# Self-attentions: value products and normalization ahead of the next step's scores

### Which function is being tuned?

```python
# layer 0 (causal)
scores = jnp.einsum('bhqd,bhkd->bhqk', q, k) * scale
mask = jnp.triu(jnp.full((t, t), NEG, jnp.float32), k=1)
attn = jax.nn.softmax(scores + mask, axis=-1)
out = jnp.einsum('bhqk,bhkd->bhqd', attn, v)
...
# layer 1 (no mask)
attn = jax.nn.softmax(jnp.einsum('bhnld,bhnmd->bhnlm', qb, kb), axis=-1)
out = jnp.einsum('bhnlm,bhnmd->bhnld', attn, vb)
```

### Which lines change?

On TensorE the scores of step u + 1 come behind the value products of step u; on ScalarE the exponential moves by one yield; on VectorE `weigh` of step u + 1 comes behind the normalization of step u. The number of yields stays three.

```diff
 TensorE
                     yield
-                    if u + 1 < HT:
-                        scores(n, h, u + 1)
-                    yield
                     if u == 0:
                         for t in range(HT):
                             evacuated(pe, ("v", n, h, t))
...
                         ins.then_inc(ready_of(key), 1)
+                    yield
+                    if u + 1 < HT:
+                        scores(n, h, u + 1)
                     yield
 ScalarE
                     yield
+                    yield
                     if u + 1 < HT:
                         exp(n, h, u + 1)
-                    yield
                     yield
 VectorE
                     yield
-                    if u + 1 < HT:
-                        weigh(n, h, u + 1)
-                    yield
                     inverse = s_sum[:, u % 2, 0:16].rearrange("p (m j r) -> p m j r", m=2, j=2)
...
                             .then_inc(freed_of(("o", n, h, u, m)), 1)
+                    yield
+                    if u + 1 < HT:
+                        weigh(n, h, u + 1)
                     yield
```

### What does the profiler show before the change?

The page is one execution under the profiler, slowest core; times in us unless marked ns, Lnnn a source line. Parts: engine busy times, 40 slices in busy tenths (PEclk is TensorE's granted clock), DMA queues, the critical chain, the costliest instruction groups (busy, mean ns, idle before and its releaser), DMA issues.

```text
span 1384.8 us, 29031 instructions
## 1 busy us (share of the span) xinstructions
PE 1256.5 (91%) x11394; PEld 726.4 (52%) x11502; DVE 861.7 (62%) x2053; ACT 584.0 (42%) x1169; POOL 383.4 (28%) x328
## 2 busy tenths in 40 slices
PE   6878899999999999999988869998899998699998
PEld 3446687788544444444444554444445555465553
DVE  6869999988432222003666684869885565656751
ACT  3547899999432222220323262322222433242520
POOL 3001100000143233222141110532440089994300
PEclk9989999999999999999999999999999998789999
DMA  8214453210344236752113110433540011110001
GB/s 230 68 56 124 121 171 112 85 50 26 62 123 105 76 91 138 221 142 76 46 18 88 37 47 0 110 90 93 142 122 1 0 33 34 61 63 1 1 24 38
DMA packets 73926, 108.30 MB, mean 78 GB/s; under 512 B 14920, under 2 KB 31816, under 8 KB 73800
## 3 DMA queue, kind: packets, MB, share of 16 engines
q1 hardware_dynamic: 49288, 74.73, 17.2%
q0 software_dynamic: 18816, 23.07, 9.6%
q10 hardware_dynamic: 5696, 8.76, 2.0%
HBM read 121.22 MB, written 2.10 MB: 89 GB/s over the span
## 4 chain that ended last, share of the span: by engine, by line
PE 68%; DVE 22%; issue 4%; ACT 4%; DMA 1%; DVEq 0%; POOL 0%; POOLq 0%; ACTq 0%
PE psum L677 41%; PE psum L1029 7%; PE psum L1356 4%; PE psum L686 3%; PE psum L915 2%; DVE stats L2157 2%; DVE big L2373 2%; DVE big L2367 2%; PE psum L1041 2%; PE psum L692 1%; PE psum L890 1%; DVE big L2125 1%; DMA ybuf<-in_ctx_dram 1%; PE psum L1174 1%; PE psum L1087 1%
## 5 line engine op out<-in xcount | busy, mean ns | idle before, releaser
L677 PE MATMUL psum<-y_mem,ring_hi 128*128 128x512 bf16 x867 | 266.3, 387 | 11.5 <-DVE y_mem L2095 4.1
L3158 POOL TENSOR_TENSOR ring_lo<-stage,ring_hi 128x512 bf16<-128x512 f32 x128 | 150.3, 1198 | 192.6 <-DMA ring_hi<-in_L_xattn_Wff_dram 76.0
L677 PE MATMUL psum<-ring_hi,y_mem 128*128 128x512 bf16 x551 | 165.2, 385 | 5.9 <-DVE ring_lo L2715 3.3
L677 PE MATMUL psum<-y_mem,ring_lo 128*128 128x512 bf16 x440 | 169.8, 386 | 0.3
L677 PEld LDWEIGHTS psum<-y_mem,ring_hi 128*128 (+1 forms) x896 | 87.3, 99 | 112.4 <-issue 9.9
L1478 ACT ACTIVATE big<-psum 100x512 bf16<-100x512 f32 (+3 forms) x208 | 109.4, 559 | 26.7 <-PE psum L686 21.0
L677 PE MATMUL psum<-ring_lo,y_mem 128*128 128x512 bf16 x347 | 115.4, 384 | 4.9 <-issue 1.7
L3153 POOL DMA_DIRECT2D ring_hi<-in_L_xattn_Wff_dram x12 | 9.6, 799 | 348.3 <-DVE big L2392 308.5
L2481 DVE TENSOR_TENSOR side<-psum,ybuf 128x512 f32<-128x512 f32 x32 | 22.1, 692 | 117.5 <-ACT ybuf L1723 117.5
L677 PEld LDWEIGHTS psum<-ring_hi,y_mem 128*128 128x128 bf16 x576 | 56.8, 99 | 72.3 <-issue 8.3
L2373 DVE TENSOR_TENSOR big<-psum,big 100x512 bf16<-100x512 f32 x128 | 87.0, 679 | 9.0 <-ACT big L1478 8.4
(11 more groups left out here) (298 smaller groups left out, 2829.0 us busy)
## 6 DMA issues: line engine op xcount, KB each, us to landing
big<-in_ctx_dram SPq DMA_DIRECT2D x64, 200.0 KB
stage<-in_L_xattn_Wff_dram SPq DMA_DIRECT2D x12, 1024.0 KB, 5.4
ybuf<-in_ctx_dram SPq DMA_DIRECT2D x50, 200.0 KB
ring_hi<-in_L_xattn_Wff_dram POOLq DMA_DIRECT2D x12, 512.0 KB, 7.4
ybuf<-in_L_ffn_W_fc_dram ACTq DMA_DIRECT2D x16, 256.0 KB, 3.1
ybuf<-in_L_ffn_W_proj_dram ACTq DMA_DIRECT2D x16, 256.0 KB, 4.5
stage<-in_L_ffn_W_fc_dram SPq DMA_DIRECT2D x4, 1024.0 KB, 5.2
stage<-in_L_ffn_W_proj_dram SPq DMA_DIRECT2D x4, 1024.0 KB, 5.1
```

Of the source, the lines that this page charges most:

```text
L677: ins = pe.matmul(bank, l, r, start=n == 0, stop=n == len(passes) - 1)
L3158: ins = pool.tensor_tensor(lo[:, k], src[:, k], hi[:, k], ALU.subtract)
```

### What were the times without the change?

| what | value |
|---|---|
| time, median of 3 | 1389.11 us (1388.33 to 1390.32) |
| profiled execution, its time and span | 1386.77 us, 1384.8 us |
| TensorE busy | 1256.5 us (91%) |
| VectorE busy | 861.7 us (62%) |
| ScalarE busy | 584.0 us (42%) |
| chain of waits that ended last | PE 68%, DVE 22%, issue 4%, ACT 4% |
| granted TensorE clock, mean | 0.969 |
| f32 transposes (L686), 416 of them | 58.4 us busy, 0.14 us each |

### What did the forecast say?

TensorE sets the pace, so what counts is whether the VectorE and ScalarE chain outlasts its cover. Layer 0 +8.5 us, layer 1 +12 less 6.5 us, sum +14, less 3 us absorbed: 1400 us, range 1391 to 1410.

### Did it help?

The kernel now needs 0.94% more time.

The changed kernel takes 1401.74 us (median of 6, 1397.18 to 1408.12) against 1388.72 us (median of 6, 1386.64 to 1394.63) for the kernel before in the same comparison: +13.0 us, ratio 1.0094, 95% interval 1.0074 to 1.0113. Its runs spread over 11 us, and the profiled execution was the slowest of them, 1408.12 us, with a span of 1406.1 us and a mean granted TensorE clock of 0.958 (0.957 to 0.963 in the six). So the two traces differ by 21.3 us, more than the medians. Of that, 4.2 us stand before the first attention (first scores at 700.7 and 704.9 us) and 5 us between the two attentions (298 and 303 us), where the two kernels are the same; the attentions themselves grew by 14 us, and what follows them is 1.7 us shorter. Totals are read from the medians here, mechanisms from the traces.

A forecast was written before the change was run, and what follows sets the result against it.

The forecast's parts named there:

- Layer 0: waits of +8.5 us: Layer 0 self-attention: TensorE waits for the exponential, 2.2 us at three first-half steps, about 2 us in the second: +8.5 us.
- Layer 1: +12 us of waits, less 6.5 us: Layer 1 self-attention: five or six exponential waits of 2 to 3 us, +12 us; value products' bank waits go, less 6.5 us.
- The 3 us taken off for absorption: Taken off the +14 us sum of both layers: 3 us that later waits on VectorE absorb.

### Why was the prediction right, and where it missed?

**The outcome.** Forecast 1400 us, measured 1401.74 us, 1.0094 times the time before. The main cause is the one forecast: in the new order only one piece of other work lies between the scores and the transposes of the probabilities, and the chain of mask, maximum, subtraction and exponential, 5.2 us from the end of the scores, outlasts it. TensorE waits 17.7 us for the exponential in the whole trace, against 2.6 us before. What shows that the length of this chain is the cause: with the maximum left out (2.6 us from the scores to the exponential's end) the new order took 1378.33 us and the old one 1376.46 us, so that the 13.0 us of difference shrank to 1.9 us with no change in TensorE's order. As this also took 28 us of work off VectorE, it shows the time through VectorE and ScalarE as the cause, and not the waits for the exponential alone: the loss can take another form, as with the scores put right behind the value products and two pieces of work behind them, where those waits fell to 1.2 us and the kernel still took 1400.02 us. That the total came so near the forecast is in part luck, as the terms below show.

**Layer 0: waits of +8.5 us.** The forecast had 2.2 us at each of three steps of the first half and about 2 us in the second. The waits came so, and a little larger: 2.1, 2.1 and 4.0 us in the first half and 1.3 us in the second, 9.5 us that the kernel before had not. But the forecast took them whole as loss, and the new order in layer 0 alone cost 6.1 us. The term that was mis-sized is what the old order had wasted: its transposes of the output waited 1.0, 0.7 and 4.2 us for the normalization, 5.8 us in all, since the exponential stood ahead of ScalarE's part of the next product, and VectorE's in-order queue had its low part ahead of the normalization. The new order gives that back: the first step, from its transposes of the probabilities to the next ones, grew from 13.4 to 14.5 us, by 1.1 us and not by 2.1, and at the third step 4.0 us of the new wait stand against 4.2 us of the old. The last waits of the attention, in which TensorE waits for banks and for the normalization, fell a little too, from 7.4 to 6.4 us, and two small ones (0.9 and 0.6 us) went. So TensorE's idle time in layer 0 rose by only 1.6 us in the two traces, of 5 us that the stretch grew.

**Layer 1: +12 us of waits, less 6.5 us.** The sum was near, +5.5 us against 5.6 us measured with the new order in layer 1 alone, and the 6.5 us of waits of the value products for the subtraction went. The parts were not right, so the sum is luck: the exponential's waits are 5.7 us in six steps, not 12, as each is about 1 us and not 2 to 3. Beside them stand 4.0 us in which the output's transposes wait for the subtraction (in the new bank rotation they take the bank of the first scores) and 4.0 us in which the value products wait for the low part of the probabilities, which in the old order the scores had covered. Both were left out of the forecast.

**The clock.** The forecast had nothing on it. In the two attentions of the traces TensorE's busy time for the same products rose by 7.0 us, as much as its idle time. In layer 0 most of that can't be put down to the change: another execution of the old order there, in the kernel with the new order in layer 1 alone, had 94.7 us at a clock of 0.92, against 92.3 us at 0.96 before and 95.7 us at 0.92 in the changed kernel. In layer 1 the old order had 98.7 us both in the kernel before and with the new order in layer 0 alone, and the new one had 102.3 us in the changed kernel and 103.4 us with the new order in layer 1 alone. There the granted clock was 0.50 from 1214 to 1244 us in the changed kernel:

```profile
1214.00:1244.00 30.00, 20.89 (x384) 16.79 (x378) 22.76 (x51) 8.81 (x13) 29.05 (x22) 0.50 0.15 42
```

Before, the longest such stretch ran from 1206 to 1219.6 us. Ahead of the fall in the changed kernel, from 1206 to 1214 us, TensorE was busy for 4.3 of 8 us. The Trainium skill, in "TensorE: Matmul & The Clock Gate", section "A second HAM failure mode: psum-queue depth-cycling", tells of a kernel that cycles through PSUM banks, where small idle times between groups of matmuls made the clock swing between half and full. The trace agrees in kind: such pauses stand here ahead of the 30 us at 0.50. How much of the 13 us is idle time and how much clock was not settled: filling the waits in layer 1's second half brought the time to 1397.38 us, filling those of both layers left it at 1402.17 us. Both parts hang on the length of the chain: with the maximum left out the two orders were 1.9 us of busy time and 2.1 us of idle time apart in the attentions, where with it they were 7.0 and 7.0.

**A table load.** Also missed, and small. ScalarE in the changed kernel, at the last step of the last attention:

```profile
1250.43 1.28 ACT L1794 ACT_TABLE_LOAD   x1 [3.62 <-DVE o_mem L2614]
1251.73 1.06 ACT L1794 ACTIVATE o_mem<-o_mem 128x1024 f32<-128x1024 f32 x1
1252.80 1.28 ACT L1911 ACT_TABLE_LOAD   x1
```

The exponential moved behind the first GELUs of the next stage (L1911), so its table has to be loaded again, 1.28 us on the path (the transposes wait 1.3 us here), and theirs after it. Before, all exponentials stood ahead of the GELUs, with one load between them. The Trainium skill, in "ScalarE: Activation LUTs", section "What ACT_TABLE_LOAD costs", gives about 1283 ns for a load and about 1380 ns more for a drain. The trace agrees with the first (1.28 us); no drain is seen, as the load starts 0.10 us behind the subtraction's end and the exponential 0.02 us behind the load.

**The 3 us taken off for absorption** by later waits on VectorE can't be seen anywhere. They about cancel the 2.4 us by which layer 0 was put too high (8.5 against 6.1 us), and that is luck. The two layers alone add up to +11.7 us, the whole change cost +13.0, and the forecast was +11.

### What carries over to other kernels?

In a software pipeline that shares an in-order engine with other work, count the cover of each latency chain from the end of its first part to the start of its last: here a chain of 5.5 us had about 7.3 us of cover (two products, the value products and four transposes), and moving one call past another left about 3.3 us (one product and the transposes). When the order changes, look as well for the waits that it takes away (here 5.8 us for the normalization in layer 0 and 6.5 us for the subtraction in layer 1) and at who now takes whose bank, as the new waits of a rotation are not in the old trace. Restoring the cover by putting value products and scores next to each other, with two pieces behind them, was no cure here: it took the waits for the exponential away (1.2 us left), and the kernel took 1400.02 us all the same, with 7.3 us of waits of the scores for their bank and TensorE busy 22 us longer than before.

### What did the runs show of the hardware?

- TensorE's clock also fell where it was idle for little: with value products and scores in a row (192 matmuls on 64x64 and 32x64 of the array) and about a microsecond of stop among them, the granted clock went from 1.00 to 0.50. Over the two attentions that kernel had 22 us more of busy time than the kernel before (213.3 against 191.0 us), with less idle time (37.7 against 40.0 us).
- Executions of the same instructions differ in clock. Layer 0 in the old order had TensorE busy for 92.3 us at a granted clock of 0.96 in one trace and for 94.7 us at 0.92 in another. Of the changed kernel's six runs, within 10.9 us, the two slowest (1408.12 and 1405.88 us) have the two lowest clocks (0.958 and 0.957); what lowers it in one execution and not in another is open.
- Without the maximum of the softmax (and, in layer 0, its subtraction) VectorE had 28.0 us less to do (833.7 against 861.7 us), and the kernel before took 1376.46 us against 1390.51 us, 14 us less. So about half of the time taken off VectorE came off the kernel, though it is TensorE that is busy for 91% of the span.
